# Selective scan with sparse experts: router ahead of the weight split, slot table made by matmuls, experts from tile 3

## The chip, the cores and the metric

The kernel runs on one core of a Trainium2 chip. The metric is the time of one execution in microseconds (us), lower is better. A core has five engines that run their own instruction streams and wait for each other by semaphores: TensorE (PE, matrix products; PEld is its weight load), VectorE (DVE), ScalarE (ACT), GpSimd (POOL) and SyncE (SP, which here only issues transfers). SBUF is the on-chip memory of 128 partitions, PSUM holds eight accumulator banks, DRAM lies outside.

## What is computed

```python
x = layernorm(x_in)                              # [2, 2048, 256], T = 4096 tokens
# selective scan, D = 256 channels, N = 16 states, over 2048 steps of each batch
delta = softplus(x @ W_delta.T + delta_bias)
B_sel, C_sel = x @ W_B.T, x @ W_C.T              # 256*16 columns each
A_bar = exp(delta * A)
h = A_bar * h + (A_bar - 1) / A * B_sel * x      # step by step
y = sum(h * C_sel, axis=N)
# 8 experts, each token goes to 2 of them
scores = x @ Wr + br
top 2 scores -> softmax weights w
h_e = gelu(x @ W1[e] + b1[e]); y_e = h_e @ W2[e] + b2[e]
out = x_in + y + sum over the token's 2 experts of w * y_e
```

Every product is made in float16 parts: an operand is split into a high and a low half, and three products (high-high, high-low, low-high) are summed in PSUM.

## The kernel before

The kernel has two stages, and between them all engines meet at a barrier (`nc.Block`).

**The prologue** (L102 to L500). SP loads x (4 MB) and then W_B and W_C in eight groups of 512 KB each, two buffers deep. DVE makes the layernorm (`bn_stats`, `normalise`, into `xcur`, two buffers of 512 tokens, called a chunk), ACT the high halves (L313, L303, L307) and POOL the low halves (L264 of x, L272 of W_C; DVE makes that of W_B, L388). PE transposes x into `xT` (L481, copied out of PSUM by L322 and L395) and multiplies it with the router's weights (L492). A loop of four rounds interleaves two weight groups and two chunks. Then DVE computes the routing alone (L415 to L464): top 2, counts for each expert, and for each token its two slots in a list in which every expert's tokens fill whole blocks of 256 (39 blocks at most). ACT and POOL meanwhile make the first softplus (L92 to L99, L281). ACT's queue fills the slot list `xs` in DRAM with zeros (L293, 10 MB).

**The scan and the experts** (from L610). The work is cut into 256 tiles g: chunk of 512 steps, half of the channels, one of 16 states. For each tile PE makes two products of six matmuls, `project_b(g+1)` and `project_c(g)` (L1165); ACT makes exp (L833) and subtracts one (L843); POOL multiplies by x (L938, `times_x`); DVE multiplies into the bank (L1047), scans (L1069), multiplies by C (L1081) and adds (L1090). Tiles in `DIRECT` (odd tiles below 84) do without ACT's and POOL's step and cost DVE an instruction more (L1043 and L1056 for L1047). The B products have banks 0 and 1, the C products 2 and 3, and up to tile 34 a third bank each (4 and 5), which the experts need afterwards. `project_b(g+1)` waits for the scan that used its bank, tile g-1 with two banks.

The experts' blocks are laid over the tiles by tables: block b starts at tile `block_start(b)`, from E0 = 36 in steps of 6 for eight blocks, then of 5. A block is a turn of its tokens (L1194, two tiles ahead), two halves of the hidden layer (`hidden`, L1214, tiles start and start+1), gelu (L881, ACT), high half (L890, ACT), low half (L960, POOL), and the second product in three parts (`down`, L1227) in the next block's tiles. DVE takes the result (L1115), POOL weighs it (L981) and adds it to `acc` in DRAM by indirect transfers (L990). While tiles 0 to 31 run, POOL writes the tokens into `xs` (L953, 64 indirect transfers). W1 and W2 are split in 32 pieces of 512 KB (L853 and L859 on ACT, L948 on POOL, stored to `wsplit` by SP), of which PE's blocks load whole experts. `take_z` (L867 to L872) makes the softplus of a later chunk, 14 times; `take_rows` (L1123) hands a chunk's y to `acc`. At the end SP waits until all of `acc` is added (L812), copies it to the output (L818), and the last chunk goes by way of DVE (L1128, L821).

## Time and profile before

| | us |
|---|---|
| median of 3 runs | 1290.58 |
| lowest, highest | 1290.12, 1294.3 |
| profiled execution | 1290.72 |
| its span (first to last instruction) | 1289.0 |
| PE busy | 1174.5 (91%) |
| DVE busy | 977.8 (76%) |
| POOL busy | 835.1 (65%) |
| ACT busy | 803.8 (62%) |
| mean granted TensorE clock | 0.983 of full speed |

The span is what the rows below divide; 1.7 us of the profiled execution lie outside it. A timeline row gives the start, the time from start to end of the instructions merged in it, the engine, the line and the tile written and read. A POOL or DVE instruction whose duration is far over its group's shortest has waited inside it. The rows of stages (windows) show busy times, but a matmul's end is modelled, so the count of matmuls tells more than their busy time.

### The profile page before, as it was taken

What the parts mean: (1) busy time and instruction counts of PE and PEld (TensorE: products, weight loads), DVE (VectorE), ACT (ScalarE), POOL (GpSimd) and SP (SyncE); (2) the same over time, 40 slices, a digit from 0 to 9 for tenths busy, and PEclk for the clock granted to TensorE, in tenths of its full rate; (3) what the DMA queues carried; (4) which work ended last, traced back from release to release, by engine and by line L of the source; (5) the groups of instructions that cost most, each with busy time, mean ns of one, the idle gap of its engine ahead of it and who ended that gap; (6) DMA issues with size and microseconds to landing.
All of it is one profiled execution on the core that took longest, in us unless ns stands there. A gap on an engine that the chain in (4) does not pass through costs nothing.

```text
span 1289.0 us, 22376 instructions
## 1 busy us (share of the span) xinstructions
PE 1174.5 (91%) x7674; PEld 730.4 (57%) x7674; DVE 977.8 (76%) x1362; ACT 803.8 (62%) x1341; POOL 835.1 (65%) x733
## 2 busy tenths in 40 slices
PE   1467887789899999999999999999999999999996
PEld 0342333455556666666666666666666666666652
DVE  6767998887777777777776866767777776776788
ACT  3553445577788775666567567576756657566631
POOL 2536788357878676665766676666675766667662
PEclk9998989999999999999999999999999999999998
DMA  9942234667768753445344354344444354334423
GB/s 295 301 126 103 80 107 141 229 209 233 260 210 270 235 139 111 119 102 141 104 111 131 93 138 131 90 121 134 105 124 122 100 136 119 107 114 105 103 62 138
DMA packets 87387, 186.96 MB, mean 145 GB/s; under 512 B 12784, under 2 KB 64880, under 8 KB 77168
## 3 DMA queue, kind: packets, MB, share of 16 engines
q1 hardware_dynamic: 59280, 152.80, 35.3%
q0 software_dynamic: 18000, 22.42, 10.6%
q10 hardware_dynamic: 10000, 10.38, 3.3%
q8 instruction: 58, 0.95, 0.3%
q14 instruction: 49, 0.40, 0.1%
HBM read 135.48 MB, written 57.96 MB: 150 GB/s over the span
## 4 chain that ended last, share of the span: by engine, by line
PE 72%; POOL 6%; DVE 6%; issue 5%; ACT 2%; DMA 1%; DVEq 0%; SPq 0%; POOLq 0%; ACTq 0%
PE bank L1165 39%; PE bank L1214 15%; PE bank L1227 15%; POOL xs L953 3%; DVE hb L1069 3%; POOL ax L938 2%; PE bank L1194 1%; PE bank L1239 1%; DVE bank L1047 1%; POOL whl L948 1%; DMA wst<-in_W 1%; DVE bank L1081 1%; PE bank L1246 1%; DVE ysum L1090 1%; DVE bank L1043 0%
## 5 line engine op out<-in xcount | busy, mean ns | idle before, releaser
L938 POOL TENSOR_TENSOR ax<-ax,x 128x512 f32<-128x512 f32 x214 | 272.1, 1279 | 287.2 <-ACT ax L843 285.2
L1165 PE MATMUL bank<-k_xT,k_WB 128*128 128x512 f16 x1536 | 379.5, 384 | 47.2 <-DVE hb L1069 34.4
L1165 PE MATMUL bank<-k_xT,k_WC 128*128 128x512 f16 x1536 | 377.0, 382 | 0.8 <-DVE ysum L1090 0.8
L1047 DVE TENSOR_TENSOR bank<-ax,bank 128x512 f32<-128x512 f32 x214 | 148.4, 693 | 222.9 <-PE bank L1165 197.9
L1165 PEld LDWEIGHTS bank<-k_xT,k_WB 128*128 128x128 f16 x1536 | 146.2, 99 | 200.8 <-DVE hb L1069 51.2
L1165 PEld LDWEIGHTS bank<-k_xT,k_WC 128*128 128x128 f16 x1536 | 151.4, 99 | 186.3 <-issue 7.2
L1069 DVE TENSOR_TENSOR_SCAN hb<-aexp,state,bank 128x512 f32<-128x512 f32 x192 | 244.4, 1273 | 0.0
L833 ACT ACTIVATE aexp<-k_dcur,k_A 128x512 f32<-128x512 f32 x256 | 180.8, 711 | 72.1 <-DVE hb L1069 66.8
L1214 PE MATMUL bank<-xbt,k_x 128*128 128x256 f16 x1872 | 218.7, 274 | 3.8 <-ACT k_x L881 3.8
L1214 PEld LDWEIGHTS bank<-xbt,k_x 128*128 128x128 f16 x1872 | 183.8, 98 | 42.9 <-ACT k_x L881 4.8
L1081 DVE SCALAR_TENSOR_TENSOR bank<-hb,k_rA,bank 128x512 f32<-128x512 f32 x240 | 179.9, 749 | 1.8
L1090 DVE TENSOR_TENSOR ysum<-ysum,bank 128x512 f32<-128x512 f32 x240 | 159.2, 664 | 0.0
L881 ACT ACTIVATE k_x<-bank,b 128x256 f32<-128x256 f32 x312 | 125.4, 473 | 35.5 <-PE bank L1214 34.3
L990 POOL DMA_INDIRECT acc<-yo,target x78 | 123.9, 1588 | 28.7 <-issue 11.9
L848 ACT ACTIVATE state<-hb 128x1 f32<-128x1 f32 x192 | 37.1, 193 | 166.4 <-DVE hb L1069 155.0
L881 ACT ACT_TABLE_LOAD x49 | 62.9, 1283 | 113.5 <-PE bank L1214 113.3
L843 ACT ACTIVATE ax<-aexp 128x512 f32<-128x512 f32 x214 | 131.1, 613 | 0.0
L1227 PE MATMUL bank<-k_x 128*128 128x256 f16 x960 | 114.6, 273 | 0.0
L1227 PEld LDWEIGHTS bank<-k_x 128*128 128x128 f16 x960 | 93.9, 98 | 23.7
L1227 PE MATMUL bank<-k_x,k_xT 128*128 128x256 f16 x608 | 102.7, 273 | 0.0
L960 POOL TENSOR_TENSOR k_x<-k_x 128x1024 f16<-128x1024 f32 x40 | 85.7, 2145 | 0.5 <-ACT k_x L890 0.5
L1227 PE MATMUL bank<-k_x,hs_low 128*128 128x256 f16 x304 | 82.9, 273 | 0.0
(144 smaller groups left out, 1321.6 us busy)
## 6 DMA issues: line engine op xcount, KB each, us to landing
k_x<-wsplit SPq DMA_DIRECT2D x78, 1024.0 KB, 4.8
wst<-in_W SPq DMA_DIRECT2D x32, 512.0 KB, 5.8
wsplit<-whl SPq DMA_DIRECT2D x32, 512.0 KB, 5.6
xs<-zero ACTq DMA_DIRECT2D x1, 10140.0 KB, 61.1
xb<-xs SPq DMA_DIRECT2D x39, 260.0 KB, 4.5
b<-in_b SPq DMA_DIRECT2D x39, 128.0 KB
k_x<-in_x SPq DMA_DIRECT2D x4, 1024.0 KB, 9.7
stB<-in_WBT SPq DMA_DIRECT2D x8, 512.0 KB, 10.0
```

The source lines that it names most:

```text
L833: nc.scalar.activation(aexp[:, g % AR], dcur[:, hf, :], ACT.Exp, scale=A[:, hf, n:n + 1]).then_inc(a_ready, 1)
L843: nc.scalar.activation(ax[:, k % MR], aexp[:, g % AR], ACT.Copy, bias=-1.0).then_inc(em1_done, 1)
L881: nc.scalar.activation(h32[:, fc, :], Hps[fc // 2 % 2][:, fc % 2 * BT:(fc % 2 + 1) * BT], ACT.Gelu_apprx_tanh, bias=b1[:, b % 2, fc:fc + 1 ...
L938: nc.gpsimd.tensor_tensor(ax[:, k % MR], ax[:, k % MR], x32[:], ALU.mult).then_inc(ax_done, 1)
L990: nc.gpsimd.indirect_dma_start(out=io["acc"], out_offset=bass.IndirectOffsetOnAxis(target[:, b % 2, s:s + 1], 0), in_=yo[:, s], in_offset= ...
L1047: v.tensor_tensor(bank, ax[:, RANK[g] % MR], bank, ALU.mult).then_inc(ux_done, 1)
L1069: v.tensor_tensor_scan(hb[:, g % HR], aexp[:, g % AR], banks[b_bank[g]][:], 0.0 if first else state[:, s:s + 1], ALU.mult, ALU.add).then_i ...
L1081: v.scalar_tensor_tensor(dst, hb[:, g % HR], keep["rA"][:, hf, n:n + 1], bank, ALU.mult, ALU.mult).then_inc(done, 1)
L1090: v.tensor_tensor(ysum[:, hf], ysum[:, hf], banks[c_bank[g]][:], ALU.add).then_inc(c_taken, 1)
L1165: ins = mm(bank[:], W[:, a, kc, n, hf * P:(hf + 1) * P], xT[:, c, b, kc, :], start=(k == 1), stop=(k == 3 * KC))
L1214: ins = mm(Hps[fc // 2 % 2][:, fc % 2 * BT:(fc % 2 + 1) * BT], w1[:, kc, a, fc * P:(fc + 1) * P], xbt[:, c, kc, :], start=(k == 1), stop=( ...
L1227: ins = mm(Yps[:, s * D:(s + 1) * D], hs[b % 2][a][:, fc, s * P:(s + 1) * P], w2[:, fc // (FC // 2), c, fc % (FC // 2), :], start=(fc == 0 ...
```

## The change

In the prologue all eight chunks of x, and the router, go ahead of most weight groups; loops are written out. POOL makes the low halves of five W_B groups too. The zero fill and the scatter into `xs` are gone. Instead x with its two gate numbers is written to DRAM in token order (`xrows`, 4.2 MB), and the slot list is inverted in the prologue: DVE makes one-hot masks of each slot's high and low part (`hot_hi`, `hot_lo`), POOL multiplies `hot_hi` by the token number, PE sums their products (64 matmuls), which gives each slot its token (`row`, `target`). `lane_ps` is a row 0..127 held in PSUM. In the loop POOL gathers each block's tokens by `row`. Experts are ordered by size, and weight pieces are split in that order, two of them in the prologue, then one each block. Blocks start at tile 3 in steps of 7 (nine blocks), then 6, and end at tile 246; the second product is spread over all tiles from start+2 of the next block to its end. `DIRECT` keeps tiles 1, 3, 5, 7. The third banks are used from tile 246 only. Rows are added to `acc` in halves of a chunk.

```diff
-META = 4
+META = 2
-E0 = 36
-EARLY, LONG, STEP = E, 6, 5
+E0 = 3
+LONG, STEP, LONGS = 7, 6, 9
 def block_start(b):
-    return E0 + LONG * min(b, EARLY) + STEP * max(b - EARLY, 0)
+    return E0 + LONG * min(b, LONGS) + STEP * max(b - LONGS, 0)
+def down_steps(b):
+    return list(range(block_start(b + 1) + 2, block_start(b + 2)))
+def down_part(b, k):
+    n = len(down_steps(b))
+    return DOWN[k * len(DOWN) // n:(k + 1) * len(DOWN) // n]
-DOWN_AT = {block_start(b + 1) + 2 + k + (b + 1 < EARLY): (b, k) for b in range(NBLK) for k in range(3)}
+DOWN_AT = {g: (b, k) for b in range(NBLK) for k, g in enumerate(down_steps(b))}
-TAKE_Y_AT = {block_start(b + 1) + 5 + (b + 1 < EARLY): b for b in range(NBLK)}
+TAKE_Y_AT = {g + 1: b for g, b in DOWN_END.items()}
-DIRECT = set(range(1, block_start(EARLY), 2))
+DIRECT = set(range(1, 8, 2))
-        allowed = always + ([spare] if g < E0 - 2 or g >= E_END else [])
+        allowed = always + ([spare] if g >= E_END else [])
-PIECE_AT = {k: E0 - 18 + 4 * k if k < 4 else block_start((k - 4) // 4) + 3 + k % 4 for k in range(SPLITS)}
+AHEAD = 2
+PIECE_AT = {2: 1, 3: 3, **{k: block_start(k - NPIECE) + 3 for k in range(NPIECE, SPLITS)}}
...
 # prologue, SP
+        for g in range(4):
+            load_group(g)
+        sp.wait_ge(zero_set, 1)
+        sp.dma_start(io["xrows"][HOLE:HOLE + 1, :], zero[:]).then_inc(keep["rows_out"], 16)
+        load_group(4)
+        sp.wait_ge(meta_set, 1)
+        sp.dma_start(io["xrows"][0:HOLE, :].rearrange("(i p) d -> p i d", p=P),
+                     xall[:, 0:NT // 2, :]).then_inc(keep["rows_out"], 16)
+        sp.dma_start(io["xrows"][HOLE + 1:T + 1, :].rearrange("(i p) d -> p i d", p=P),
+                     xall[:, NT // 2:NT, :]).then_inc(keep["rows_out"], 16)
+        for g in range(5, NG):
+            load_group(g)
+        sp.wait_ge(order_set, 1)
+        sp.wait_ge(table_made, 1)
+        for k in range(W_BUF):
+            load_piece(sp, io, keep, k)
+        for k in range(AHEAD):
+            store_piece(sp, io, keep, k)
+            load_piece(sp, io, keep, k + W_BUF)
...
 # prologue, POOL
+        for c in range(5):
+            x_low(c)
+        c_low(0)
+        x_low(5)
+        x_low(6)
+        b_low(1)
+        x_low(7)
+        c_low(1)
+        for g in (2, 3):
+            b_low(g)
+            c_low(g)
         pool.wait_ge(ln_ready, 1)
+        nc.gpsimd.tensor_tensor(dcur[:], rel, zt, ALU.add).then_inc(delta_ready, 1)
+        for k in range(2):
+            pool.wait_ge(hi_made, k + 1)
+            nc.gpsimd.tensor_tensor(hot_hi[:, k], hot_hi[:, k], tid[:].unsqueeze(2).broadcast_to([P, NT, NS]),
+                                    ALU.mult).then_inc(hi_named, 1)
+        for g in range(4, NG):
+            b_low(g)
+            c_low(g)
+        for k in range(AHEAD):
+            low_piece(nc, pool, keep, k)
...
 # prologue, DVE, behind the two slots of each token
+        for k in range(2):
+            v.tensor_tensor(hot_hi[:, k], slot_hi[:, k].unsqueeze(2).broadcast_to([P, NT, NS]),
+                            lane_ps[:, 0:NS].unsqueeze(1).broadcast_to([P, NT, NS]), ALU.is_equal).then_inc(hi_made, 1)
+        ch.run(v.tensor_reduce(rank[:], larger[:], AX.X, ALU.add))
+        ch.run(v.tensor_tensor(weighed[:], across(rank[:]), along(lane[:, 0:E]), ALU.is_equal))
...
+        dve.sem_inc(order_set, 1)
         dve.wait_ge(gap_exp, 1)
...
+        ch.run(v.tensor_tensor(xall[:, :, D + 1], gate[:, 1, :], gate[:, 0, :], ALU.subtract))
+        dve.sem_inc(meta_set, 1)
...
 # loop, POOL
-            if g < NT:
-                scatter(2 * g)
-                scatter(2 * g + 1)
+                if block_start(b) + 3 == g:
+                    slot_data(b)
+                if block_start(b) + 4 == g and b + 2 < NBLK:
+                    gather(b + 2)
```

The first place is the end of the prologue on POOL: `k_WC<-stC` and `k_WB<-stB` are weight halves, `k_dcur` is the first delta, `k_wst<-k_wst,tid` the masks times the token number, `k_whl` a piece's low half. Before:

```order
L264 TENSOR_TENSOR k_x<-xcur,k_x 128x4x256
L275 REGISTER_ALU
L275 COMPARE_AND_BRANCH
L272 TENSOR_TENSOR k_WC<-stC,k_WC 128x2x512 x2
L281 TENSOR_TENSOR k_dcur<-rel,zt 128x1024
L1298 UNCONDITIONAL_BRANCH
```

Now:

```order
L415 TENSOR_TENSOR k_x<-xcur,k_x 128x4x256
L426 TENSOR_TENSOR k_WC<-stC,k_WC 128x2x512
L421 TENSOR_TENSOR k_WB<-stB,k_WB 128x2x512
L426 TENSOR_TENSOR k_WC<-stC,k_WC 128x2x512
L421 TENSOR_TENSOR k_WB<-stB,k_WB 128x2x512
L426 TENSOR_TENSOR k_WC<-stC,k_WC 128x2x512
L441 TENSOR_TENSOR k_dcur<-soft 128x1024
L444 TENSOR_TENSOR k_wst<-k_wst,tid 128x2496 x2
L421 TENSOR_TENSOR k_WB<-stB,k_WB 128x2x512
L426 TENSOR_TENSOR k_WC<-stC,k_WC 128x2x512
L421 TENSOR_TENSOR k_WB<-stB,k_WB 128x2x512
L426 TENSOR_TENSOR k_WC<-stC,k_WC 128x2x512 x3
```

Eleven weight halves, the masks and (behind the last row) two pieces now follow the last chunk of x, where two halves did.

The second place is SP in the prologue, where `xrows` is the token copy in DRAM and `k_order` the experts' order that a piece's load reads. Before, after the small loads:

```order
L230 DMA stB<-in_WBT 128x2x512
L232 DMA stC<-in_WCT 128x2x512
L229 REGISTER_ALU
L230 ISA
L230 DMA stB<-in_WBT 128x2x512
L232 DMA stC<-in_WCT 128x2x512
L225 REGISTER_ALU
L225 COMPARE_AND_BRANCH
L1298 UNCONDITIONAL_BRANCH
L723 UNCONDITIONAL_BRANCH
L730 DMA wst<-in_W 128x1024 x3
```

Now:

```order
L366 DMA xrows<-zero 1x258
L358 DMA stB<-in_WBT 128x2x512
L361 DMA stC<-in_WCT 128x2x512
L369 DMA xrows<-k_x 128x16x258
L371 DMA xrows<-k_x 128x16x258
L358 DMA stB<-in_WBT 128x2x512
L361 DMA stC<-in_WCT 128x2x512
L358 DMA stB<-in_WBT 128x2x512
L361 DMA stC<-in_WCT 128x2x512
L358 DMA stB<-in_WBT 128x2x512
L361 DMA stC<-in_WCT 128x2x512
L168 TENSOR_LOAD k_order
```

The two writes of `xrows` stand ahead of the last three weight groups (5, 6 and 7) on the same queue, and the pieces behind them still in the prologue.

The third place is PE in the middle of the loop, from a block's second hidden half to the next block. Before (`k_x` holds weights and hidden values, L1227 is `down`, L1194 the turn):

```order
L1214 MATMUL bank<-xbt,k_x 128x256 x24
L1165 MATMUL bank<-k_xT,k_WB 128x512 x6
L1165 MATMUL bank<-k_xT,k_WC 128x512 x6
L1227 MATMUL bank<-k_x 128x256 x18
L1165 MATMUL bank<-k_xT,k_WB 128x512 x6
L1165 MATMUL bank<-k_xT,k_WC 128x512 x6
L1227 MATMUL bank<-k_x 128x256 x15
L1194 MATMUL bank<-k_ident,xb 128x128 x8
```

Now:

```order
L1267 MATMUL bank<-xbt,k_x 128x256 x24
L1221 MATMUL bank<-k_xT,k_WB 128x512 x6
L1221 MATMUL bank<-k_xT,k_WC 128x512 x6
L1280 MATMUL bank<-k_x 128x256 x12
L1221 MATMUL bank<-k_xT,k_WB 128x512 x6
L1221 MATMUL bank<-k_xT,k_WC 128x512 x6
L1280 MATMUL bank<-k_x 128x256 x12
L1221 MATMUL bank<-k_xT,k_WB 128x512 x6
L1221 MATMUL bank<-k_xT,k_WC 128x512 x6
L1280 MATMUL bank<-k_x 128x256 x12
L1250 MATMUL bank<-k_ident,xb 128x128 x8
```

Each tile now carries 12 matmuls of `down`, where three tiles carried 18, 15 and 15.

## Rows read from the trace of the kernel before

**Rows 1.** The page: the span.

```profile
span 1289.0 us, 22376 instructions
```

**Rows 2.** Windows: stretch, length, busy of PE, PEld, DVE, ACT, POOL, clock, DMA share, GB/s.

```profile
0.00:80.00 80.00, 30.70 (x314) 24.84 (x314) 55.35 (x97) 39.95 (x43) 35.77 (x32) 1.00 1.01 291
103.40:241.10 137.70, 113.77 (x474) 46.62 (x475) 119.41 (x163) 60.11 (x117) 103.01 (x95) 0.93 0.42 147
472.00:1227.50 755.50, 753.85 (x5160) 495.02 (x5159) 551.66 (x742) 493.17 (x851) 499.51 (x457) 1.00 0.43 116
```

**Rows 3.** PE's timeline: first hidden half of blocks 0, 1, 9, 10, 11.

```profile
241.14 2.78 PE L1214 MATMUL bank<-xbt,k_x 128*128 128x256 f16 x24
...
268.21 2.78 PE L1214 MATMUL bank<-xbt,k_x 128*128 128x256 f16 x24
...
496.35 2.78 PE L1214 MATMUL bank<-xbt,k_x 128*128 128x256 f16 x24
...
520.23 2.78 PE L1214 MATMUL bank<-xbt,k_x 128*128 128x256 f16 x24
...
545.40 2.78 PE L1214 MATMUL bank<-xbt,k_x 128*128 128x256 f16 x24
```

**Rows 4.** The chain of waits, steady stage: start, length, what.

```profile
1204.04 2.59 PE bank L1165 x12
1206.63 2.62 PE bank L1214 x24
```

**Rows 5.** Timeline, block 0: PE's B products, and what ended the wait before.

```profile
252.92 1.47 PE L1165 MATMUL bank<-k_xT,k_WB 128*128 128x512 f16 x6 [0.76 <-DVE hb L1069]
...
256.54 1.47 PE L1165 MATMUL bank<-k_xT,k_WB 128*128 128x512 f16 x6 [0.86 <-DVE hb L1069]
```

**Rows 6.** Timeline of the prologue: DVE beside POOL.

```profile
49.59 6.33 DVE L378 TENSOR_SCALAR xcur<-k_x,mean,rstd 128x256 f32 x8
...
50.88 2.12 POOL L272 TENSOR_TENSOR k_WC<-stC,k_WC 128x1024 f32 x1 [2.30 <-ACT k_WC L307]
...
52.96 2.17 POOL L264 TENSOR_TENSOR k_x<-xcur,k_x 128x1024 f32 x1
```

**Rows 7.** One line's instructions: ns shortest, median, longest.

```profile
L378 DVE TENSOR_SCALAR xcur<-k_x,mean,rstd x32: 400/402/2270, 23.4 to 68.5; 128x256 f32 x24, 128x256 f32<-128x256 f32 x8
...
L1100 DVE SCALAR_TENSOR_TENSOR second<-xb,own x39: 149/1134/2560, 257.6 to 1223.5; 128x2 f32<-128x2 f32 x39
```

**Rows 8.** Timeline of the routing, the first softplus and the barrier.

```profile
85.77 0.42 DVE L415 SCALAR_TENSOR_TENSOR sc<-bank,brb 128x256 f32<-128x256 f32 x1 [4.05 <-PE bank L492]
...
91.26 0.19 DVE L425 TENSOR_TENSOR k_w<-mx 128x32 f32<-128x32 f32 x1
...
97.92 0.42 DVE L450 TENSOR_REDUCE slotf<-tmp 128x32 f32<-128x256 f32 x1
...
103.46 4.05 PE L1165 MATMUL bank<-k_xT,k_WB 128*128 128x512 f16 x12 [9.66 <-PEq L1298]
...
109.10 1.21 DVE L1069 TENSOR_TENSOR_SCAN hb<-aexp,bank 128x512 f32<-128x512 f32 x1
```

**Rows 9.** Groups with shapes: busy, mean ns, idle before.

```profile
L305 ACT ACTIVATE stC<-stC 128x1024 f32<-128x1024 f32 x8 | 8.4, 1050 | 4.1 <-DMA stC<-in_WCT 4.1
...
L953 POOL DMA_INDIRECT xs<-k_x,k_slot x64 | 62.9, 983 | 16.9 <-issue 16.9
```

**Rows 10.** Transfers: issues, KB each, median us to landing.

```profile
wst<-in_W SPq DMA_DIRECT2D x32, 512.0 KB, 5.8
...
acc<-in_x SPq DMA_DIRECT2D x1, 16.5
```

**Rows 11.** Timeline of the end.

```profile
1245.87 0.68 DVE L1115 SCALAR_TENSOR_TENSOR yo<-bank,b 128x512 f32<-128x512 f32 x1
...
1254.75 1.19 SPq L818 DMA_DIRECT2D out<-acc  x2
```

**Rows 12.** The output copies: us to landing, shortest, median, longest.

```profile
DMA to landing us min/median/max: 9.5/11.0/12.5
```

More of the change, by code:

```diff
@@ L54 @@
 NPIECE = 4
-META = 4
+META = 2
+NS = NSLOT // P
+ROUND = float(3 << 22)
+HOLE = T // 2
 class Chain:
@@ L69, in run @@
         self.eng.wait_ge(self.sem, self.n)
-def project_z(nc, keep, out, c, done):
-    for hf in range(KC):
-        k = 0
-        for kc in range(KC):
-            for a, b in ((0, 0), (0, 1), (1, 0)):
-                k += 1
-                ins = nc.tensor.matmul(out[hf][:], keep["Wd"][:, a, kc, hf * P:(hf + 1) * P],
-                                       keep["xT"][:, bass.ds(c, 1), b, kc, :].squeeze(1),
-                                       start=(k == 1), stop=(k == 3 * KC))
-    ins.then_inc(done, 1)
@@ L594, in adds_before @@
     for g in range(TILE_N + 8):
-        for c in range(NCH - 1):
-            if row_add_step(c) == g:
-                count["row", c] = n
-                n += 1
+        if g - 3 in ROW_AT and ROW_AT[g - 3][0] < NCH - 1:
+            count[("row",) + ROW_AT[g - 3]] = n
+            n += 1
         if g - 3 in TAKE_Y_AT:
@@ new lines, in place_of, with project_z @@
+def place_of(eng, keep, b):
+    return bass.ds(eng.value_load(keep["eblk"][0:1, b:b + 1], min_val=0, max_val=E - 1), 1)
+def expert_of(eng, keep, b):
+    return bass.ds(eng.value_load(keep["eid"][0:1, b:b + 1], min_val=0, max_val=E - 1), 1)
+def project_z(nc, keep, out, c, done):
+    for hf in range(KC):
+        k = 0
+        for kc in range(KC):
+            for a, b in ((0, 0), (0, 1), (1, 0)):
+                k += 1
+                ins = nc.tensor.matmul(out[hf][:], keep["Wd"][:, a, kc, hf * P:(hf + 1) * P],
+                                       keep["xT"][:, bass.ds(c, 1), b, kc, :].squeeze(1),
+                                       start=(k == 1), stop=(k == 3 * KC))
+    ins.then_inc(done, 1)
@@ new lines, in softplus_parts @@
+def softplus_parts(nc, act, keep, src, z_ready, z_count, chain, chain_at, taken, ln_done):
+    act.wait_ge(z_ready, z_count)
+    for hf in range(KC):
+        bias = keep["dbias"][:, hf:hf + 1]
+        nc.scalar.activation(keep["zt"][:, hf], src[hf][:], ACT.Abs, scale=1.0 / WSCALE, bias=bias).then_inc(chain, 1)
+        ins = nc.scalar.activation(keep["rel"][:, hf], src[hf][:], ACT.Relu, scale=1.0 / WSCALE, bias=bias)
+        if taken is not None:
+            ins.then_inc(taken, 1)
+    act.wait_ge(chain, chain_at + KC)
+    nc.scalar.activation(keep["zt"], keep["zt"], ACT.Exp, scale=-1.0).then_inc(chain, 1)
+    act.wait_ge(chain, chain_at + (KC + 1))
+    nc.scalar.activation(keep["zt"], keep["zt"], ACT.Ln, bias=1.0).then_inc(ln_done, 1)
@@ L913, in _ @@
                 less_one(g + MR - 1)
-            for k in range(SPLITS):
+            for k in range(AHEAD, SPLITS):
                 if PIECE_AT[k] == g:
-                    high_piece(k)
+                    high_piece(nc, act, keep, k)
     @block.gpsimd
```

1071 lines of the change are left out of this document (532 added, 539 removed).

## The prediction

> **What bounds the kernel now.** I read the windows first, since the shares of the whole span mix stages. In the 755.5 us from block 9 on, PE is busy 753.85 us at full granted clock while DVE, ACT and POOL stand at 65 to 73% [rows 2]: there only less PE work, or work laid elsewhere, helps. In the 137.7 us behind the barrier, in which tiles 0 to 35 run without experts, PE starts only 474 matmuls [rows 2]; at 2.59 us for twelve [rows 4] that is 102 us, so some 35 us of PE are free. The 103.4 us before the barrier give PE little, 314 short instructions in the first 80 us [rows 2]. The matmul total hardly changes with this edit: 256 tiles, 39 blocks. So the question is how much of the 35 us is filled and what the prologue costs. Span and profiled execution are 1289.0 [rows 1] and 1290.7 us, 1.7 us apart; the sum below is made for the span, and the execution lies at the median of the runs.
>
> **The loop, from the first hidden half (H0).** A block of five tiles takes PE 23.88 us (496.35 to 520.23 [rows 3]), and 1.29 more where a softplus product falls in it (520.23 to 545.40 [rows 3]). A tile more is 2.59 us [rows 4], so a block of six needs 26.47, one of seven 29.06. Nine of seven and thirty of six are 1055.6 us. Block 0 has no second product beside it (two halves' worth, 2 x 2.62 [rows 4]): -5.2. Fourteen softplus products: +18.1. Fifteen row turns at an estimated 0.44 (four matmuls): +6.6. Tiles 246 to 251 carry 6 x 2.59 and the last second product: +20.8. PE ends there at H0 + 1095.9 if it never waits.
>
> It waits at a tile that is too light. Two B products follow each other at 3.62 us in block 0 with the scan as releaser (252.92 to 256.54 [rows 5]); with two banks no tile is shorter. Spreading `down` is meant for this: twelve matmuls make 2.59 + 1.31 = 3.90 us, over the bound; the nine-matmul tiles of the long blocks have 3.57, just under it, some 3 us in all. Block 0 stays light: before it took 27.07 us (241.14 to 268.21 [rows 3]) where PE had 21.8 us of work, 5.3 lost; with one light tile more I take 6. For ACT's softplus runs, pieces and POOL's gathers I take 4, from 0 to 25. Stalls: 13.
>
> **Start of the loop.** Before, PE starts at 103.46 and the first scan at 109.10 [rows 8]. Now POOL issues two gathers first. No gather is in the trace; the nearest row is the scatter, 0.98 us and 0.26 of issue gap [rows 9], 2.5 for two, of which I let 1.5 show, since POOL waited for ACT there. First scan done at +8.3, two more at about 4 us each [rows 5], then a B and a C product, 2.6: H0 is the barrier + 19. The weights of block 0 are then there: a piece takes 5.8 us to land [rows 10], a store and a load of that size about 11.
>
> **The end.** Before, DVE takes the last block at 1245.87 and SP issues the output copies at 1254.75, 8.9 us later [rows 11]; the later one lands 12.5 us after its issue [rows 12], 20 us before the end and hidden. Now the last block is taken at tile 252. DVE needs from there some 19 us (43.1 before from 1245.87 to 1289.0 [rows 1, 11], less eight tiles at an estimated 3.0 us, a twelfth of what the close leaves of it). The copies need 8.9 + 0.6 + 12.5 = 22, and the last chunk's transfer lies behind them: 24. The cover of the copies is gone, 5 us. The loop from the barrier is 19 + 1095.9 + 13 + 24 = 1152 us; before it was 1289.0 - 103.4 = 1185.6. It gains 34.
>
> **The prologue.** Removed: 10 MB of zeros. Added: POOL work of five W_B halves, two masks and two pieces. The chain, step by step.
>
> *x.* Normalising starts at 23.4 [rows 7]; four at 0.40 and ACT's copy, 1.05 [rows 9], give POOL its first chunk at 26. POOL needs 2.13 for a low half [rows 6]. DVE cannot work beside it: eight normalises took 6.33 us instead of 3.2 while two POOL instructions ran [rows 6], one of them up to 2.27 us [rows 7]. In that row DVE had waited since about 51.0, and at 52.96 POOL's next instruction went ahead of it again. So a chunk is 2.13 + two remaining normalises 0.8 + ACT 1.05 + 0.1 = 4.1 us. Two chunks at 2.13, six at 4.1, two weight halves between them 4.3, ACT's own weight copies 1.5: the last low half at 61, and with turn, copies and scores (an estimated 4.5) the scores are there at 65 instead of 85.8 [rows 8]. By the Trainium skill, "SBUF — State Buffer", Who interferes with whom, whichever of the two starts first holds the shared port pair for one instruction and the other blocks; first come, first served would have let DVE in at 53.0, which the row contradicts. By the page a chunk would be nearer 3.5 us and the sum 4 us lower.
>
> *Routing.* 12.6 us to the slots (85.77 to 98.34 [rows 8]); +1.4 for the new small steps; two masks of 2496 elements at 1.02 ns (256 elements take 0.42, 512 take 0.68 [rows 8, 11]), 5.4; order and gates 2.6. Alone that is 22 us: gates at 87. But it isn't alone any more. POOL was idle beside the routing; now weight halves of groups 2 and 3 are queued there, one each 2.13 us, and ACT delivers one each 2.1 (2 x 1.05 [rows 9]), so POOL has no gap. A DVE instruction of two elements with both inputs in SBUF took 0.15 us at the shortest and 1.13 at the median, 2.56 at the longest [rows 7]. About half the routing steps are of this kind. I put the first hold at 9 us (four halves, 8.5). The second begins when the masks are made: POOL multiplies them, 2 x 2496 at 2.08 ns (2.13 for 1024) = 10.4 us, then has W_B and W_C of group 4 ready, 4.3, while DVE's next step (`weighed`, rank against lane, both in SBUF) stands ready 3 us into it: 12. Gates at 108.
>
> *Behind the gates* SP writes `xrows`, 4.2 MB, and only then issues groups 5 to 7. The trace has no such write; 4.2 MB DRAM to DRAM landed in 16.5 us [rows 10], and at 291 GB/s [rows 2] it is 14.5. With the next 512 KB, group 5 is there at 126.5. From there ACT 2.2, POOL 2.1 and 2.1 until both buffers are free, the load 4 to 5.8 [rows 10], ACT 2.1, two pieces on ACT 4.2, POOL 2.1, and SP's last issues with the barrier, 1.5: 20.5 us. The barrier is at 147 instead of 103.4, 44 later. PE's table products (64, some 1 us behind the last mask) are off this path.
>
> **Sum**: 147 + 1152 = 1299 us span, 1300.6 us; 10 us over the time before.
>
> **Rivals.** *A, the above*: 1300.6, from 1292 to 1309. *B, the port holds little*: masks and small steps slip into POOL's gaps, since ACT or the loads come late and POOL waits. Then the gates are at 87 to 90, the barrier at 126, the time 1279.6, with a quicker x stage 1275; from 1266 to 1286. For it speaks that POOL had waits ahead of nearly each such instruction (2.30 us in [rows 6]); against, that behind the routing it has four finished inputs. It decides at a barrier of 137: if 10 of the 21 us are missing, the kernel is faster. *C, the weight loads don't queue behind `xrows`*: they share the engines and land some 12 us sooner: 1288, about no change. By the Trainium skill, "DMA: Bandwidth & Descriptors", Queues, rings and completion order, each ring is consumed in order, which speaks for A; no row here shows a load behind a large write. *D, POOL late in the loop*: it is busy 66% now, 16.1 us a block [rows 2]; a six-tile block adds a piece 2.1, a tile's multiply 1.1 to 1.3, gathers 2.5: 22 of 26.5 us, 82%, but bunched around the adds. If each block loses 0.7 us, +25 on A: 1325. It decides if POOL comes over 3 us late with a tile.
>
> **Chances.** A 0.46, B 0.30, C 0.14, D 0.10. A measurement of this kernel tells about 0.3%, 3.9 us, from no change: 1286.7 to 1294.5. Faster is B; the same is C with the low edge of A, 0.18; slower is the rest of A with D, 0.52. The likeliest is 1300; its own range is 1292 to 1309. The range for 8 in 10 takes in B and C and the upper edge of A, and leaves out most of D and what lies past B: 1266 to 1314.
>
> **What would show it.** In the new profile: first scores used at about 65; long durations of two-element to 256-element DVE steps behind it, while POOL's rows touch; `meta_set`'s writes at 108 (under 95 is B); group 5's loads landing over 15 us after issue (under 6 is C); first PE product of the loop at 147; block starts 26.5 and 29.1 apart (a wait of PE for DVE behind POOL `ax` is D); output copies landing behind the last scan. It is wrong above all if the barrier is under 137.

## The result: 2% slower, and where the time stands in the profile after

The changed kernel took 1316.43 us (median of four runs, 1314.92 to 1318.07), the kernel before beside it 1290.98 (four runs, 1290.12 to 1294.3). The ratio is 1.0193, with a 95% interval from 1.017 to 1.0215. The prediction had 1300.0 us and a range up to 1314. The direction was right, the size was not: the time lies 2.4 us above the upper end. The profiled run has a span of 1316.3 us, 27.3 longer than before [rows 1].

The page of the kernel after: span, busy time of each engine, and PE's busy tenths in 40 slices.

```profile
span 1316.3 us, 21788 instructions
...
PE 1150.3 (87%) x7610; PEld 720.1 (55%) x7610; DVE 947.4 (72%) x1266; ACT 827.4 (63%) x1386; POOL 920.7 (70%) x722
...
PE   1501699999899999999999999999999999999995
```

Windows of the same kernel, from the prologue to the steady stage; the columns are those of [rows 2].

```profile
0.00:140.30 140.30, 25.55 (x335) 21.45 (x336) 102.13 (x160) 60.52 (x66) 65.00 (x45) 0.68 0.45 139
...
280.00:408.00 128.00, 120.44 (x773) 73.73 (x772) 92.31 (x121) 87.51 (x154) 92.98 (x73) 1.00 0.45 124
408.00:663.00 255.00, 249.13 (x1638) 156.88 (x1637) 182.79 (x239) 177.97 (x298) 197.13 (x156) 1.00 0.48 136
663.00:913.00 250.00, 244.38 (x1615) 154.66 (x1613) 177.30 (x235) 174.51 (x295) 196.73 (x155) 1.00 0.50 142
```

The first row is the longer prologue. The last two are the surprise: before, PE had 1.65 us of idle time in 755.5 [rows 2]; now it has 5.9 in 255 and 5.6 in 250, at full granted clock. Something holds PE again and again in a stage that was PE's alone. It isn't the clock, which is granted in full there. In the prologue it is lower: 0.68 over the first row, and 0.50 (the lower of the two levels, 1.2 GHz) from 51 us to the loop's start, where the kernel before had 0.95 over its 103.4 us. What that costs a prologue in which PE has little work, no run shows.

**The prologue** came as forecast, only sooner. The timeline of the routing: DVE's steps beside POOL's weight halves, and the last step of the gates.

```profile
61.59 2.12 POOL L421 TENSOR_TENSOR k_WB<-stB,k_WB 128x1024 f16<-128x1024 f32 x1 [2.18 <-ACT k_WB L456]
...
62.20 1.80 DVE L604 TENSOR_TENSOR tmp<-sc,mx 128x256 f32<-128x256 f32 x1
63.68 2.31 POOL L426 TENSOR_TENSOR k_WC<-stC,k_WC 128x1024 f16<-128x1024 f32 x1
64.03 2.23 DVE L605 TENSOR_TENSOR tmp<-tmp,rev 128x256 f32<-128x256 f32 x1
...
71.27 0.42 DVE L604 TENSOR_TENSOR tmp<-sc,mx 128x256 f32<-128x256 f32 x1
...
90.73 4.29 DVE L649 TENSOR_TENSOR weighed<-weighed,lane 128x64 f32<-128x64 f32 x1
...
100.01 0.22 DVE L658 TENSOR_TENSOR k_x<-gate 128x32 f32<-128x32 f32 x1
```

The same step (L604) takes 1.80 us beside POOL and 0.42 nine microseconds later beside nothing. Against steps beside nothing, the steps of this kind lose 8.5 us in the first hold (L604, L605, L607, L609, and L637 behind the softplus sum) and 8.9 in the second (L648, L649, L651, L654).

Then the queue. SP's and ACT's rows of the timeline behind the gates, and the loop's first product on PE (that of before is in [rows 8]).

```profile
100.72 1.98 SPq L371 DMA_DIRECT2D xrows<-k_x  x1
102.74 6.56 SPq L358 DMA_DIRECT2D stB<-in_WBT  x1
...
118.84 1.06 ACT L456 ACTIVATE stB<-stB 128x1024 f32<-128x1024 f32 x1 [35.54 <-DMA stB<-in_WBT]
...
140.26 4.14 PE L1221 MATMUL bank<-k_xT,k_WB 128*128 128x512 f16 x12 [29.73 <-PEq L1359]
```

ACT waited 35.54 us for group 5, which came 18.6 us behind the gates; the sum had 18.5. The loop starts at 140.3, 36.8 us later than before; the forecast had 147.

**The loop.** It lasts 1176.0 us from its first product, 9.5 less than before, where 34 less were forecast. PE's timeline gives the starts of the blocks as in [rows 3]: the first hidden halves of blocks 15, 16, 17 and 18.

```profile
605.55 2.78 PE L1267 MATMUL bank<-xbt,k_x 128*128 128x256 f16 x24
...
634.77 2.78 PE L1267 MATMUL bank<-xbt,k_x 128*128 128x256 f16 x24
...
662.75 2.78 PE L1267 MATMUL bank<-xbt,k_x 128*128 128x256 f16 x24
...
689.21 2.78 PE L1267 MATMUL bank<-xbt,k_x 128*128 128x256 f16 x24
```

Block 17 takes 26.46 us, the forecast price of six tiles to the hundredth. Block 16, with a softplus product, takes 27.98 where 26.47 + 1.29 = 27.76 are its work. Block 15, with a row turn, takes 29.22 where 26.90 are. So I laid every block's length beside its work (26.47 or 29.06, 1.29 for a softplus product, 0.43 for a row turn, 5.2 less for block 0). What is over:

| blocks | count | over the work, us | sum |
|---|---|---|---|
| block 0 | 1 | 4.1 | 4.1 |
| row turn at the block's first tile | 9 | 2.2 to 5.4 | 27.5 |
| row turn at the second tile | 5 | 0 | 0 |
| softplus product, seven tiles, at tile 0 or 1 | 3 | 1.7 to 2.4 | 6.1 |
| softplus product, six tiles, at tile 0 or 1 | 8 | 0.2 to 0.5 | 3.0 |
| softplus product at tile 2 or 3 | 3 | 0 | 0 |
| neither of the two | 9 | 0 | 0 |

These are 40.7 us of stalls where the sum had 13. The sharpest line is between row turns at the first tile and at the second: 27.5 us against nothing. At the first tile the block is also taken (`take_y`), since the spread puts the last `down` part at the last tile of the next block. And in POOL's program the row add and the block's scatters then stand in one step. POOL's timeline in block 15:

```profile
603.86 1.27 POOL L1016 TENSOR_TENSOR ax<-ax,x 128x512 f32<-128x512 f32 x1 [2.44 <-ACT ax L932]
609.80 1.44 POOL L1073 DMA_DIRECT2D acc<-base  x1 [4.67 <-DVE base L1181]
610.67 1.64 POOL L1055 TENSOR_TENSOR yo<-yo,wslot 128x512 f32<-128x512 f32 x1
615.14 1.68 POOL L1063 DMA_INDIRECT acc<-yo,k_target  x1 [2.83 <-DMA acc<-base]
617.12 1.57 POOL L1063 DMA_INDIRECT acc<-yo,k_target  x1 [0.30 <-issue]
...
619.15 1.27 POOL L1016 TENSOR_TENSOR ax<-ax,x 128x512 f32<-128x512 f32 x1
```

and what follows from it on DVE and PE in the same stretch:

```profile
620.45 0.70 DVE L1117 TENSOR_TENSOR bank<-ax,bank 128x512 f32<-128x512 f32 x1 [1.95 <-POOL ax L1016]
...
626.33 0.70 DVE L1117 TENSOR_TENSOR bank<-ax,bank 128x512 f32<-128x512 f32 x1 [2.76 <-POOL ax L1016]
...
628.27 1.47 PE L1221 MATMUL bank<-k_xT,k_WB 128*128 128x512 f16 x6 [1.36 <-DVE hb L1139]
```

POOL stands 4.67 us for DVE's `base`, issues the row add, multiplies the block by its gates, and stands 2.83 us more until the row add has landed. Scatters and row add may meet in the same rows of `acc`, so the kernel lets none of them start before all earlier ones have landed (semaphore `added`). Behind the two waits are queued two scatters, the slot data, two gathers and the multiplies of the next tiles. From the multiply at 603.86 to the next of a tile, at 619.15, pass 15 us, four tiles. That eats POOL's lead, DVE waits 1.95 and 2.76 us for `ax`, and PE for DVE. Over the kernel, by the waits:

```profile
POOL acc L1073 <- DVE base L1181: 39.1, 9, 4.7
POOL acc L1063 <- DMA acc<-base: 27.7, 9, 3.7
```

Nine times each, for the nine blocks. The kernel before has the second wait too, in its own waits, twice, but there it stands alone:

```profile
POOL acc L990 <- DMA acc<-base: 6.2, 2, 4.7
```

The longer of the two, 4.7 us at 748.25, falls in a block that takes 23.99 us instead of 23.88, and the shorter, 1.5 us at 1061.38, in a block that loses nothing. So such a wait by itself cost that kernel 0.1 us. In the changed kernel each of the nine blocks has both, 4.5 to 4.7 and 2.7 to 3.2 us in all but one (2.3 and 3.7).

**The end** was as forecast: the last block is taken at 1292.08, and from PE's last part (1291.4) to the span's end are 24.9 us, against 24. The output copies are issued at 1300.2 and 1300.8 and land 9.8 and 13.1 us later, behind the last scan.

### The profile page after: what moved, and what is told of

It reads as the page before. It is cut to its first block and busy times, and to the rows that moved or that the text cites. A ratio compares the mean times of both kernels' runs of the same rounds, so it can differ in the third digit from the quotient of the medians.

```text
span 1316.3 us, 21788 instructions
## 1 busy us (share of the span) xinstructions
PE 1150.3 (87%) x7610; PEld 720.1 (55%) x7610; DVE 947.4 (72%) x1266; ACT 827.4 (63%) x1386; POOL 920.7 (70%) x722
## 5 line engine op out<-in xcount | busy, mean ns | idle before, releaser
L1016 POOL TENSOR_TENSOR ax<-ax,x 128x512 f32<-128x512 f32 x252 | 318.5, 1274 | 186.3 <-ACT ax L932 184.3
L1221 PE MATMUL bank<-k_xT,k_WB 128*128 128x512 f16 x1536 | 374.9, 380 | 66.4 <-DVE hb L1139 36.4
L1117 DVE TENSOR_TENSOR bank<-ax,bank 128x512 f32<-128x512 f32 x252 | 175.2, 695 | 310.5 <-PE bank L1221 216.1
L1267 PEld LDWEIGHTS bank<-xbt,k_x 128*128 128x128 f16 x1872 | 183.2, 98 | 37.8
L1063 POOL DMA_INDIRECT acc<-yo,k_target x78 | 125.6, 1610 | 48.4 <-DMA acc<-base 27.7
L932 ACT ACTIVATE ax<-aexp 128x512 f32<-128x512 f32 x252 | 154.4, 613 | 0.0
L1280 PE MATMUL bank<-k_x 128*128 128x256 f16 x960 | 119.0, 273 | 0.0
L1280 PE MATMUL bank<-k_x,hs 128*128 128x256 f16 x912 | 112.6, 273 | 0.0
L1280 PEld LDWEIGHTS bank<-k_x,hs 128*128 128x128 f16 x912 | 89.2, 98 | 27.4
L1029 POOL DMA_INDIRECT xb<-xrows,k_row x78 | 78.7, 1009 | 21.2 <-issue 17.6
```

Of the source, the lines that this page charges most:

```text
L932: nc.scalar.activation(ax[:, k % MR], aexp[:, g % AR], ACT.Copy, bias=-1.0).then_inc(em1_done, 1)
L1016: nc.gpsimd.tensor_tensor(ax[:, k % MR], ax[:, k % MR], x32[:], ALU.mult).then_inc(ax_done, 1)
L1063: nc.gpsimd.indirect_dma_start(out=io["acc"], out_offset=bass.IndirectOffsetOnAxis(keep["target"][:, b * BS + s:b * BS + s + 1], 0), in_=y ...
L1117: v.tensor_tensor(bank, ax[:, RANK[g] % MR], bank, ALU.mult).then_inc(ux_done, 1)
L1221: ins = mm(bank[:], W[:, a, kc, n, hf * P:(hf + 1) * P], xT[:, c, b, kc, :], start=(k == 1), stop=(k == 3 * KC))
L1267: ins = mm(Hps[fc // 2 % 2][:, fc % 2 * BT:(fc % 2 + 1) * BT], w1[:, kc, a, fc * P:(fc + 1) * P], xbt[:, c, kc, :], start=(k == 1), stop=( ...
```

## Experiments

All times are medians in microseconds; the kernel before took 1289.15, 1289.09 and 1289.54 beside the three groups of runs. The changed kernel was measured once, beside 1290.98, so a difference from its 1316.43 is uncertain by about 2 us; where it matters, the blocks in the traces tell more.

### Row turns off the first tile, and all on it

```diff
+def row_tile(g):
+    while any(k in TURN_AT for k in (g - 2, g - 1, g, g + 1)):
+        g += 1
+    return g
-ROW_AT = {quiet(c * TILES + 21 + 16 * hf): (c, hf) for c in range(NCH) for hf in range(KC) if (c, hf) < (NCH - 1, 1)}
+ROW_AT = {row_tile(c * TILES + 21 + 16 * hf): (c, hf) for c in range(NCH) for hf in range(KC) if (c, hf) < (NCH - 1, 1)}
```

> The changed kernel with nine of its fourteen row turns one tile later, so that none stands at a block's first tile; nothing else. In the changed kernel's trace the nine blocks with a row turn at the block's first tile last 2.2 to 5.4 us longer than their PE work, 27.5 us together, the five with it at the second tile lose nothing; and the scatter of POOL waits there 27.7 us in nine times for the row add to land. Theory (the scatter waits for the row add, and everything behind it on POOL with it): 27 us come back, 1289 us, from 1285 to 1293, and the waits of the scatter for the row add are gone. Rival (POOL simply has too much in a block with a row add, wherever it stands): the stalls move with the add, 1312 to 1318.

Measured: 1289.93 us (ten runs), 1.0005 of the kernel before, interval 0.9991 to 1.0018. All fourteen row blocks now last 26.90 or 29.49 us, their work. Block 15 on PE, and POOL in it:

```profile
593.10 2.78 PE L1274 MATMUL bank<-xbt,k_x 128*128 128x256 f16 x24
...
620.00 2.78 PE L1274 MATMUL bank<-xbt,k_x 128*128 128x256 f16 x24
```

```profile
595.89 1.56 POOL L1070 DMA_INDIRECT acc<-yo,k_target  x1 [0.30 <-issue]
...
599.23 1.27 POOL L1023 TENSOR_TENSOR ax<-ax,x 128x512 f32<-128x512 f32 x1 [1.27 <-ACT ax L939]
600.46 2.13 POOL L1043 TENSOR_TENSOR hs<-k_x,hs 128x1024 f16<-128x1024 f32 x1
...
602.56 1.40 POOL L1080 DMA_DIRECT2D acc<-base  x1
```

Neither wait is left. A multiply and a low half stand between scatters and row add; when POOL comes to the row add, `base` is there and the scatters have landed. The opposite edit moves the other five turns to the next first tile:

```diff
+    while g - 2 not in TURN_AT:
+        g += 1
```

> The opposite edit: the five row turns that stand at a block's second tile go to the next block's first tile. Theory of the scatter that waits for the row add: five more blocks lose 2.6 us each in the six-tile stretch and some 4 in the seven-tile one, 14 us, so 1330 us, from 1325 to 1335. Rival (POOL's load): the number of row adds is the same, so 1314 to 1319.

Measured: 1329.71 us, 13.3 more than the changed kernel. The wait of the scatters for the row add is there 13 times, 37.8 us. One edit of place, made in both directions, gives 26.5 us back and takes 13.3, both as expected from the trace. The price of one place is less even than expected: the five blocks that got a row turn lose 0.8 to 4.6 us by it.

### The turn stays, POOL's row add goes one tile later

```diff
-            if g - 3 in ROW_AT and ROW_AT[g - 3][0] < NCH - 1:
-                add_rows(*ROW_AT[g - 3])
+            if g - 4 in ROW_AT and ROW_AT[g - 4][0] < NCH - 1:
+                add_rows(*ROW_AT[g - 4])
```

> The changed kernel with every row add issued by POOL one tile later; PE's row turns and DVE's takes stay where they are, nine of them at a block's first tile. In the changed kernel POOL waits twice in such a block, about 4.5 us for DVE's base ahead of the row add and about 3 us for its landing ahead of the scatters. Theory (the order in POOL's queue is what costs, not the place of the turn): both waits go, since scatters, a multiply and a low half now stand between; 27 us less, 1287 to 1293 us. Rival (PE's turn and DVE's take at the first tile, beside the block's take and the first hidden half, are what costs): 1312 to 1318 us.

Measured: 1290.13 us (ten runs), the same as with the turns moved, and neither wait is left. So it isn't the place of the turn on PE, nor DVE's take beside the block's. It is the order in POOL's queue. No run takes only one of the two waits out of these nine blocks, so how the 27 us divide between them isn't shown.

### The spread of the down products undone

```diff
-    return list(range(block_start(b + 1) + 2, block_start(b + 2)))
+    return list(range(block_start(b + 1) + 2, block_start(b + 1) + 5))
```

> The changed kernel with the spread of the down products undone: sixteen pairs of products in three tiles (15, 15, 18 matmuls) as in the kernel before, in place of four or five tiles of nine or twelve. The last part then ends three tiles into the next block and the block is taken there, three or four tiles behind the row turn at offset 0. So the nine losses of scatter behind row add should go (27 us less), and one bare tile (two in a long block) of 2.59 us of PE work appears where DVE and the two banks allow none under 3.0 to 3.6. Theory (a bare tile costs 0.5 to 1.0 us, the spread is worth that): 30 x 0.5 to 1.0 and 9 x 1 to 2 us on 1316 - 27 - 3 (the last block ends sooner): 1310 to 1334 us. Rival (the heavy tiles ahead let DVE run ahead, and a bare tile is free): 1284 to 1292 us, and then the spread did no more than put block adds beside row adds.

Measured: 1317.29 us, as slow as the changed kernel, for another reason. PE's timeline of block 10, its start and the wait behind the bare tile:

```profile
464.78 2.78 PE L1267 MATMUL bank<-xbt,k_x 128*128 128x256 f16 x24
...
490.00 1.47 PE L1221 MATMUL bank<-k_xT,k_WB 128*128 128x512 f16 x6 [0.75 <-DVE hb L1139]
```

Every six-tile block has this one wait (0.69 or 0.75) and, without a row turn or a softplus product, takes 27.3 to 27.4 us in place of 26.47; nearly every seven-tile block loses 1.4 to 1.5. Together some 39 us. The losses of the row blocks and of the softplus blocks are gone, 36.6 us: the block is now taken at the next block's sixth tile. POOL still waits in these row blocks, but once in each: six times 2.6 to 3.7 us for `base`, three times 2.7 to 3.6 for scatters to land ahead of the row add. They lose no more than the other blocks, so here too a wait that stands alone costs nothing. So the spread did what it is for, 0.92 us a block, and gave it all back by putting take, scatters, slot data and gathers beside the row turn and the softplus product. The kernel before shows the price of a bare tile in its own six-tile stage, 0.76 us of wait (PE's timeline of its block 5), and it too has 27.39 there:

```profile
388.12 2.78 PE L1214 MATMUL bank<-xbt,k_x 128*128 128x256 f16 x24
...
399.46 1.47 PE L1165 MATMUL bank<-k_xT,k_WB 128*128 128x512 f16 x6 [0.76 <-DVE hb L1069]
```

### POOL held beside the routing

```diff
         c_low(1)
+        pool.wait_ge(meta_set, 1)
         for g in (2, 3):
             b_low(g)
             c_low(g)
```

> The changed kernel with POOL held, behind x's low halves and those of groups 0 and 1, until the gates are written; its weight halves of groups 2 and 3, the softplus sum and the masks' products come behind. In the changed kernel nine DVE steps of the routing take 17.6 us more than the same or like steps beside no POOL work, and the gates come at 100.3. Theory (the two engines hold each other off): each of these steps falls to 0.2 to 0.6 us, the gates come at 83; the rows are written 12 us sooner, the loop starts at 128 to 132, 1304 to 1308 us. Rival (the steps are long for a reason of their own, or POOL's work comes late and holds the weight loads): gates at 95 to 100, loop at 140 or later, 1316 to 1325 us.

Measured (one run): 1307.04 us. DVE's timeline, the step that had 1.80, the one that had 4.29, and the last of the gates; then PE's first product of the loop:

```profile
63.23 0.42 DVE L605 TENSOR_TENSOR tmp<-sc,mx 128x256 f32<-128x256 f32 x1
...
81.84 0.22 DVE L650 TENSOR_TENSOR weighed<-weighed,lane 128x64 f32<-128x64 f32 x1
...
83.73 0.22 DVE L659 TENSOR_TENSOR k_x<-gate 128x32 f32<-128x32 f32 x1
```

```profile
130.12 4.19 PE L1222 MATMUL bank<-k_xT,k_WB 128*128 128x512 f16 x12 [24.13 <-PEq L1360]
```

Each long step falls to its lone price, and the gates come at 84.0. The long steps were POOL's doing.

### The writes of xrows on ACT's queue

```diff
-        sp.dma_start(io["xrows"][0:HOLE, :].rearrange("(i p) d -> p i d", p=P),
-                     xall[:, 0:NT // 2, :]).then_inc(keep["rows_out"], 16)
...
+        b_high(4)
+        c_high(4)
+        act.wait_ge(meta_set, 1)
+        act.dma_start(io["xrows"][0:HOLE, :].rearrange("(i p) d -> p i d", p=P),
+                     xall[:, 0:NT // 2, :]).then_inc(keep["rows_out"], 16)
...
```

> The changed kernel with the two writes of xrows (4.2 MB) issued by ACT on its own queue, behind its halves of group 4; SP still waits for the gates and then issues groups 5 to 7. Theory (in the changed kernel the weight loads stand behind the writes in one queue): group 5's load, issued at 101 instead of 103, lands within 6 to 9 us, ACT gets it at 108 instead of 118.8, and the loop starts at 129 to 133, 1305 to 1309 us. Rival (write and load share the DMA engines, whatever the queue): it lands 14 us or more after its issue, the loop starts at 137 to 141, 1313 to 1317 us.

Measured (one run): 1309.63 us. SP's first load behind the gates, ACT's second write, and ACT's use of group 5:

```profile
101.33 0.37 SPq L358 DMA_DIRECT2D stB<-in_WBT  x1
...
101.83 6.42 ACTq L516 DMA_DIRECT2D xrows<-k_x  x1
108.29 1.06 ACT L452 ACTIVATE stB<-stB 128x1024 f32<-128x1024 f32 x1 [23.96 <-issue]
```

Group 5 is used at 108.3 instead of 118.8, and even that is ACT's own delay, since its second write kept it 6.42 us in the issue. The load itself had landed at 105.74, 4.4 us after its issue. So the loads did stand behind the writes in one queue. The rival is not nothing: the other loads issued beside the writes landed 8 to 11 us after their issue, group 7's 8.3 (3.6 in the changed kernel), and ACT waited 5.38 us for that one. The loop starts at 133.64, 6.6 us sooner than in the changed kernel where group 5 was used 10.5 sooner, and start and time both lie 0.6 us above the ranges expected.

### Gates ahead of the masks, and the best of all

On the kernel with the row turns moved (1289.93), DVE makes rank, order and gates ahead of the masks:

```diff
-        for k in range(2):
-            v.tensor_tensor(hot_hi[:, k], slot_hi[:, k].unsqueeze(2).broadcast_to([P, NT, NS]),
-                            lane_ps[:, 0:NS].unsqueeze(1).broadcast_to([P, NT, NS]), ALU.is_equal).then_inc(hi_made, 1)
         ch.run(v.tensor_reduce(rank[:], larger[:], AX.X, ALU.add))
...
         dve.sem_inc(meta_set, 1)
+        for k in range(2):
+            v.tensor_tensor(hot_hi[:, k], slot_hi[:, k].unsqueeze(2).broadcast_to([P, NT, NS]),
+                            lane_ps[:, 0:NS].unsqueeze(1).broadcast_to([P, NT, NS]), ALU.is_equal).then_inc(hi_made, 1)
```

> The kernel with the row turns off the first tile (1289.9 us) in which DVE makes rank, order and gates ahead of the two masks of 2496 elements, no longer behind them and beside POOL's products of the masks. The steps moved take 1.7 us more than 1.2 beside nothing; masks, 5.4 us, and the second hold, 8.9 us, leave the chain to the gates. Theory: gates at 86 instead of 100.3, group 5 used by ACT at 104 to 105 instead of 118.8, loop from 125 to 129, 1275 to 1279 us. Rival (POOL, whose masks come 3 us later, or the table sets the loop's start): loop from 135 or later, 1285 us or more.

Measured: 1275.99 us, 0.9901 of the kernel before (0.9884 to 0.9917). DVE's last step of the gates, ACT's use of group 5, and PE's first product:

```profile
86.86 0.22 DVE L661 TENSOR_TENSOR k_x<-gate 128x32 f32<-128x32 f32 x1
```

```profile
104.86 1.06 ACT L463 ACTIVATE stB<-stB 128x1024 f32<-128x1024 f32 x1 [20.53 <-DMA stB<-in_WBT]
```

```profile
126.57 4.36 PE L1227 MATMUL bank<-k_xT,k_WB 128*128 128x512 f16 x12 [23.86 <-PEq L1365]
```

Then xrows on ACT's queue, with groups 5 to 7 loaded as their buffers come free:

```diff
-        sp.wait_ge(meta_set, 1)
-        sp.dma_start(io["xrows"][0:HOLE, :].rearrange("(i p) d -> p i d", p=P),
...
         for g in range(4, NG):
+            if g == 6:
+                act.wait_ge(meta_set, 1)
+                act.dma_start(io["xrows"][0:HOLE, :].rearrange("(i p) d -> p i d", p=P),
...
             b_high(g)
```

> The same, and the two writes of xrows on ACT's queue behind ACT's halves of group 5, with groups 5 to 7 issued by SP as their buffers come free, no longer behind the gates. If the loads' place behind the writes is what still holds the weights, the loop starts at 121 to 125 and the time is 1271 to 1275 us; if POOL's own work (masks 8.7, halves and pieces 2.1 each, back to back from 89) already sets the start, it is within 2 us of the kernel with only the gates ahead.

Measured: 1274.27 us, the loop from 123.97. Both numbers that were expected for the first outcome came out, but the difference, 1.7 us, fits the second as well: what was worth 6.6 us with late gates is worth 2.6 with early ones. POOL's own work is now close behind: from 90.17 to 107.4 it is without a gap. Of the 2.6 us the profiled execution lost 1.2 again: the granted clock was at its lower level from 133.6 to 137.0, and the first hidden half came 19.05 us behind the first product, where it is 17.8 in the other kernels. And last, the softplus products:

```diff
+def z_tile(g):
+    while any(k in TURN_AT for k in (g - 3, g - 2, g - 1, g, g + 1)):
+        g += 1
+    return g
-Z_AT = {quiet(c * TILES + 13 + 15 * hf): (c + 1, hf) for c in range(NCH - 1) for hf in range(KC)}
+Z_AT = {z_tile(c * TILES + 13 + 15 * hf): (c + 1, hf) for c in range(NCH - 1) for hf in range(KC)}
```

> The same, and each softplus product at the third tile of its block or later, instead of the first or second for twelve of fourteen. In the changed kernel the softplus blocks at offset 0 or 1 lose 0.2 to 0.5 us (six tiles) and 1.7 to 2.4 us (seven tiles), 9.1 us in all, and those at offset 2 or 3 lose nothing. Theory (ACT's softplus run coincides with gelus, pieces and POOL's adds): 7 to 9 us less than the kernel without this edit. Rival (the run costs the same wherever it stands beyond the first tiles): within 2 us of it.

Eleven of the fourteen move, not twelve; the other three already stood at the third tile or later.

Measured: 1265.40 us (1264.92 to 1265.90), 0.9818 of the kernel before (0.9802 to 0.9835), 8.9 less than without this edit, where 7 to 9 were expected. The spans of the two traces differ by 9.0 us: the blocks give 8.4 and the clock just named 1.2, and 0.6 are lost elsewhere. Block 16 with its softplus product on PE, 27.76 us from start to start (27.98 in the changed kernel):

```profile
598.47 2.78 PE L1281 MATMUL bank<-xbt,k_x 128*128 128x256 f16 x24
...
626.23 2.78 PE L1281 MATMUL bank<-xbt,k_x 128*128 128x256 f16 x24
```

Thirty-six of the 38 block intervals now are their work to 0.02 us; block 0 is 4.1 over it and block 4 0.66. Of the 40.7 us of stalls 36 are gone, and the kernel beats both, by 24 and 51 us. That the place of a softplus product costs is shown; which engine's queue makes the cost at the first two tiles is not.

Whether POOL or the gates set the start by then, the same hold of POOL as above tells, on this kernel:

```diff
         c_low(1)
+        pool.wait_ge(meta_set, 1)
         for g in (2, 3):
```

> The best kernel so far (1265.4 us: rows and softplus products off the first tiles, gates ahead of the masks, xrows on ACT's queue) with POOL held until the gates as in the run with POOL held. DVE's routing loses nothing to POOL (8.6 us less, gates at 77.5 to 78.5 instead of 87.1), but POOL, idle from 61, then has four halves of 2.1, the softplus sum 2.4, masks 8.7 and four halves 8.5 in a row from 78, to 106; without the hold it ends the same work at 107.4. Theory (POOL's own queue sets the loop's start now, the hold only moves the loss): within 3 us of 1265.4, most likely 1 to 2 us below. Rival (the gates set the start): 6 to 9 us less, 1256 to 1259 us.

Measured: 1265.98 us. The gates come at 79.1, 8 us sooner than in the kernel without the hold (87.3), and the loop starts at 124.97, 1.0 later. With the hold, ACT's first write of xrows, POOL's last half of group 5 and its next instruction; then the same half without the hold:

```profile
92.96 0.39 ACTq L528 DMA_DIRECT2D xrows<-k_x  x1
...
104.77 2.13 POOL L435 TENSOR_TENSOR k_WC<-stC,k_WC 128x1024 f16<-128x1024 f32 x1
113.55 2.28 POOL L435 TENSOR_TENSOR k_WC<-stC,k_WC 128x1024 f16<-128x1024 f32 x1 [6.65 <-ACT k_WC L466]
```

```profile
105.14 2.36 POOL L435 TENSOR_TENSOR k_WC<-stC,k_WC 128x1024 f16<-128x1024 f32 x1
```

POOL comes to the same point at the same time, within 0.6 us: the eight microseconds on DVE were bought with POOL's idle time. The time lies in the range expected, but the run tests less than it was meant to. The writes of xrows stand behind ACT's halves of group 5, and POOL's hold made these later too, so the writes were issued at 92.96 instead of 87.56, 5.4 later in spite of the earlier gates. Group 6's two loads then landed 8.9 and 8.5 us after their issue instead of 3.9 and 4.6, and POOL stood 6.65 us for ACT's half behind them. So the run shows that the loss to POOL on DVE costs nothing as long as POOL itself ends no sooner. Whether gates eight us earlier would be worth something with the writes ahead of these halves is not tested.

## Why the prediction was right and wrong, step by step

| term of the sum | forecast | measured |
|---|---|---|
| scores used | 65 | 60.8 |
| gates | 108 | 100.2 |
| group 5 in | gates + 18.5 | gates + 18.6 |
| from there to the loop's first product | 20.5 | 21.4 |
| barrier | 147 | 140.3 |
| first hidden half | + 19 | + 17.8 |
| PE's work to tile 251 | 1095.9 | some 1093 |
| stalls | 13 | some 40 |
| end | 24 | 24.9 |
| span | 1299 | 1316.3 |

**Mechanism A was what happened, up to the loop.** POOL's instructions held the routing, the loads queued behind xrows, the barrier came over the 137 at which the change pays. Rival B (little contention) is refuted by the nine long steps and by the run with POOL held, rival C (loads that don't queue) by the run with ACT's queue.

**Scores at 65: mis-sized, 4 us too late.** I let two weight halves of POOL come on top of the chunk loop. They fell into POOL's own gaps, of 1.3 to 2.5 us a chunk: from low half to low half of x took 3.7 to 5.6 us, halves included. I had also taken from [rows 6] that POOL's next instruction goes ahead of a waiting DVE. In the new trace it doesn't, and the old rows speak against it too. Two POOL instructions of 2.12 and 2.17 us stand back to back in [rows 6], and a normalise held through both would have lasted over 4 us, but the longest of that line is 2.27 [rows 7]: one normalise got in between the two. L604 waits out one POOL instruction and gets in, and L649, ready just behind the start of a mask, waits out that one mask of 4.3 us, not more. By the Trainium skill, "SBUF — State Buffer", Who interferes with whom, whichever issues first has the shared port pair for the whole instruction; the trace agrees, with 1.38 us of wait behind 62.20, until about the end of POOL's instruction at 63.71. Going by that rule the sum would have had the scores at 61, and 60.8 came. That this fits so closely is luck in part: that sum has the two weight halves on top, which cost little, and chunks of 3.5 us, where those without a weight half took 3.7 to 5.1.

**Holds of 9 and 12 us: 8.5 and 8.9.** The first was right. The second was too long: the masks took POOL 4.3 us each, not 5.2, and W_B and W_C of group 4 held only short steps.

**Behind the gates: right.** 18.6 us to group 5 and 21.4 from there. By the Trainium skill, "DMA: Bandwidth & Descriptors", Queues, rings and completion order, each ring is consumed in order; the run with ACT's queue agrees, 7 us from issue to use in place of 16.

**The stalls: the step that failed.** The sum had 13 us of stalls and the trace has 40.6; what the other terms had too much (6.7 us at the barrier, 1.2 to the first hidden half, 2.6 for tile 246) hid a part of that. The forecast put 4 us, "from 0 to 25", for softplus runs, pieces and gathers, and gave a rival, D, for POOL late in the loop: 0.7 us a block, 25 in all, chance 0.10. D's sign is in the trace, DVE waiting for POOL's `ax` and PE for DVE, and its 25 us are near the 27.5 for rows, though 9.1 for softplus come on top. Its mechanism, a loss in each block from POOL's load, was not what happened: POOL's load harms nowhere by itself, since 9 blocks without either product and 14 row blocks with the adds apart lose nothing at the same POOL work. What harms is one place in the order. I priced the row turn as four matmuls (0.44, right to 0.01) and forgot what hangs on it: `base`, the row add, its landing, and the scatters behind it. The diff made it visible: `TAKE_Y_AT` moves to the first tile of a block, `quiet` pushes row turns to that tile, and POOL serves both three tiles later in one step. The wait was there too, up to 4.7 us for `acc<-base` in the waits of the kernel before, but not its price, since alone it cost that kernel 0.1 us; what was to be seen was that two such waits now come one behind the other. Had I counted nine such places at 3 us, the barrier of 147 would have made 1326, and with the barrier as it came 1319.

**Smaller terms.** Block 0 lost 4.1 us, not 6. The nine-matmul tiles of the long blocks, 3.57 us, lose nothing (29.05 and 29.49 are the work), not 3. Tile 246 was counted twice, 2.6. Spreading `down` was said to bring a tile over the bound, without a price for the alternative; it is 0.92 us a six-tile block, and the row that shows it stands in the kernel before.

**The gain of the early start is real.** With the row turns moved, the loop takes 1147.8 us from its first product (139.67 to the end of a span of 1287.5), 37.7 less than before, where 34 were forecast. The prologue's 36.2 us more take it all. That is why that kernel stands at the time before.

## What to carry to other kernels

When an edit moves a step on one engine, list what every other engine does in the same slot of its own program, DMAs and their landings too, and look for two that add into the same memory: the second waits for the first to land, and everything queued behind it on that engine waits along. One such wait was covered by the engine's lead here; two in a row were not. In a periodic schedule, tabulate each rare event by its offset in the period; two that coincide after the change and didn't before were worth 27.5 us here, and the average load of POOL nothing. And before shortening a chain, ask which engine is late at its end: 14 us off the gates were worth 13 on the loop's start while the loads waited for them, and eight more, bought by holding POOL, were worth nothing.
